# Hybrid two-layer model: decays, copies and the first scan of the state space in another order, its output in two banks, and the factor of the second norms taken from the layer norm's moments

## What was changed

The layer norm ahead of retention and of the state space makes two roots at once: the one of the variance, and the one of the product of both norms, from the same moments, and writes `normal` first and `xn` behind it. The squares, their mean, the second root and the second scaled copy at both openings go, as do the products without use that stood there. In the state space ACT's copies (`take_c(1)`, `bT`, `take_u`) and the second set of decays change places, `rest_rows(0)` moves ahead of two steps of the softplus, the two products of `warmed` go, the first scan stands ahead of the second product, the last pair's rows are both made on DVE, the residual is put in ahead of the last `add`, and the output goes to two banks with the products in order of the feature half. The products without use behind three stages (first attention, retention, state space) go from 4 to 3.

```diff
-def dve_layer_norm(nc, sh, dve, chain, x, x_taken):
+def dve_layer_norm(nc, sh, dve, chain, x, x_taken, root_eps=None):
...
-    nc.vector.tensor_scalar(sh.var_eps[:, :], sh.moments[:, :, 1], LN_EPS, None, ALU.add).then_inc(sh.var_ready, 1)
+    if root_eps is not None:
+        nc.vector.tensor_scalar(sh.var_eps[:, 1, :], sh.moments[:, :, 1], 1.0 + root_eps, root_eps * LN_EPS, ALU.mult, ALU.add)
+    nc.vector.tensor_scalar(sh.var_eps[:, 0, :], sh.moments[:, :, 1], LN_EPS, None, ALU.add).then_inc(sh.var_ready, 1)
     if x_taken:
...
     dve.wait_ge(sh.rstd_ready, sh.norms)
+    if root_eps is not None:
+        sh.roots += 1
+        for j in range(CT):
+            nc.vector.tensor_scalar(sh.normal[:, j, :], sh.x[:, j, :], sh.moments[:, j, 0:1], sh.rstd[:, 1, j:j + 1],
+                                    ALU.subtract, ALU.mult).then_inc(sh.rooted, 1)
     for j in range(CT):
-        nc.vector.tensor_scalar(sh.xn[:, j, :], sh.x[:, j, :], sh.moments[:, j, 0:1], sh.rstd[:, j:j + 1],
+        nc.vector.tensor_scalar(sh.xn[:, j, :], sh.x[:, j, :], sh.moments[:, j, 0:1], sh.rstd[:, 0, j:j + 1],
                                 ALU.subtract, ALU.mult).then_inc(sh.normed, 1)
 
...
-def pool_rstd(nc, sh, pool):
+def pool_rstd(nc, sh, pool, roots=1):
     pool.wait_ge(sh.var_ready, sh.norms + 1)
-    nc.gpsimd.tensor_tensor(sh.rstd[:, :], sh.var_eps[:, :], sh.minus_half[:, 0:CT], ALU.pow).then_inc(sh.rstd_ready, 1)
+    flat = lambda t: t[:, 0:roots, :].rearrange("p a j -> p (a j)")
+    nc.gpsimd.tensor_tensor(flat(sh.rstd), flat(sh.var_eps), sh.minus_half[:, 0:roots * CT], ALU.pow).then_inc(sh.rstd_ready, 1)
 
...
-def pe_normed_features(nc, sh, pe, banks, done):
-
+def pe_normed_features(nc, sh, pe, banks, done, root=False):
+
+    ready, count, src = (sh.rooted, sh.roots, sh.normal) if root else (sh.normed, sh.norms, sh.xn)
     for j in range(CT):
-        pe.wait_ge(sh.normed, CT * (sh.norms - 1) + j + 1)
+        pe.wait_ge(ready, CT * (count - 1) + j + 1)
         for kc in range(KC):
-            last = nc.tensor.transpose(banks[kc][:, j * P:(j + 1) * P], sh.xn[:, j, kc * P:(kc + 1) * P], sh.ident[:, :])
+            last = nc.tensor.transpose(banks[kc][:, j * P:(j + 1) * P], src[:, j, kc * P:(kc + 1) * P], sh.ident[:, :])
             if j == CT - 1:
...
-            pe_stay_busy(nc, sh, zb[:, :, :], 4)
+            pe_stay_busy(nc, sh, zb[:, :, :], 3)
...
-            sh.wait_normed(pe)
-            pe_stay_busy(nc, sh, E[:, 0, :], 2)
-            pe.wait_ge(normed, 1)
-            turn(normal, A, xT_banked)
+            pe_normed_features(nc, sh, pe, (A[:, 0, :], A[:, 1, :]), xT_banked, root=True)
             pe.wait_ge(xT_ready, 1)
             pe.wait_ge(*loads.wqkvg_in)
...
-            pe_stay_busy(nc, sh, A[:, 0, :], 4)
+            pe_stay_busy(nc, sh, A[:, 0, :], 3)
...
-            sh.wait_normed(act)
-            for j in range(CT):
-                last = nc.scalar.activation(square[:, j, :], sh.xn[:, j, :], ACT.Square, accum_out=squares[:, j:j + 1])
-            last.then_inc(sq_done, 1)
...
-            root(1)
...
-            dve.wait_ge(sq_done, 1)
-            mean_square()
-            dve.wait_ge(r_ready, 1)
-            scale_rows(sh.xn)
...
-            sh.wait_normed(pe)
-            pe_stay_busy(nc, sh, spare[:, :, :], 2)
-            pe.wait_ge(normed, 1)
-            pe_features(nc, normal, sh.ident, (x_turned[:, 0, 0, :], x_turned[:, 1, 0, :]), turned)
-            pe_features(nc, sh.xn, sh.ident, (hs_turned[:, 0, :], hs_turned[:, 1, :]), turned)
+            pe_normed_features(nc, sh, pe, (x_turned[:, 0, 0, :], x_turned[:, 1, 0, :]), turned, root=True)
+            pe_normed_features(nc, sh, pe, (hs_turned[:, 0, :], hs_turned[:, 1, :]), turned)
...
-            for _ in range(2):
-                last = nc.tensor.matmul(dbu[1][:, 0, :, :], sh.ident[:, :], sh.xT[:, :, :], start=True, stop=True,
-                                        skip_group_check=True)
-            last.then_inc(warmed, 1)
...
             def add(k):
-                pe.wait_ge(hc_ready, k + 1)
-                if k == PAIRS - 1:
-                    pe.wait_ge(last_hc, 1)
+                pe.wait_ge(hc_ready, min(k + 1, PAIRS - 1))
                 if k == 0:
                     pe.wait_ge(rest_ready, 2)
                 for i in range(2):
+                    if k == PAIRS - 1:
+                        pe.wait_ge(last_hc, i + 1)
                     for m in range(KC):
...
-            for k in range(PAIRS - LAG, PAIRS):
+            for k in range(PAIRS - LAG, PAIRS - 1):
                 add(k)
             pe.wait_ge(dbu_ready, len(direct))
-            pe_residual(nc, sh, b_rows[0][:, :, :])
-            pe.wait_ge(y_ready, 1)
+            for j in range(CT):
+                nc.tensor.matmul(b_rows[j][:, 0, :], sh.ident[:, :], sh.x[:, j, :], start=True, stop=False, skip_group_check=True)
+            add(PAIRS - 1)
             pe.wait_ge(*loads.w_out_in)
-            for j in range(CT):
-                for kc in range(KC):
-                    last = nc.tensor.matmul(b_rows[0][:, j, :], yT[:, kc, j * P:(j + 1) * P], w_out[:, kc, :],
+            for kc in range(KC):
+                pe.wait_ge(y_ready, kc + 1)
+                for j in range(CT):
+                    last = nc.tensor.matmul(b_rows[j][:, 0, :], yT[:, kc, j * P:(j + 1) * P], w_out[:, kc, :],
                                             start=False, stop=kc == KC - 1, skip_group_check=True)
-            last.then_inc(proj_out, 1)
-            pe_stay_busy(nc, sh, spare[:, :, :], 4)
+                    if kc == KC - 1:
+                        last.then_inc(proj_out, 1)
+            pe_stay_busy(nc, sh, spare[:, :, :], 3)
 
         @block.scalar
         def _(act):
-            sh.wait_normed(act)
-            for j in range(CT):
-                last = nc.scalar.activation(square[:, j, :], sh.xn[:, j, :], ACT.Square, accum_out=squares[:, j:j + 1])
-            last.then_inc(sq_done, 1)
...
-            sh.wait_normed(act)
-            for j in range(CT):
-                last = nc.scalar.activation(square[:, j, :], sh.xn[:, j, :], ACT.Square, accum_out=squares[:, j:j + 1])
-            last.then_inc(sq_done, 1)
+            act.wait_ge(sh.var_ready, sh.norms)
...
             take_c(0)
             mid(0)
-            take_c(1)
-            act.wait_ge(bT_done, 1)
-            nc.scalar.activation(bT[:, :, :], b_turned, ACT.Copy).then_inc(bT_ready, 1)
+            nc.scalar.activation(warm[:, :], gated_bias[:, :], ACT.Exp)
...
             decays(0)
+            act.wait_ge(bT_done, 1)
+            nc.scalar.activation(bT[:, :, :], b_turned, ACT.Copy).then_inc(bT_ready, 1)
             for k in range(PAIRS):
+                if k == 0:
+                    take_u()
                 if k + 1 < PAIRS:
                     decays(k + 1)
                 if k == 0:
-                    take_u()
+                    take_c(1)
                 if by_turning(k + 2) and k + 2 < PAIRS:
                     scale(k + 2)
...
-            act_finish(nc, sh, act, [(sh.x[:, :, :], b_rows[0][:, :, :])])
+            act_finish(nc, sh, act, [(sh.x[:, j, :], b_rows[j][:, 0, :]) for j in range(CT)])
...
-            pool.wait_ge(ms_ready, 1)
-            nc.gpsimd.tensor_tensor(rr[:, :], ms[:, :], sh.minus_half[:, 0:CT], ALU.pow).then_inc(r_ready, 1)
             for k in range(PAIRS):
-                i, n = k % DEEP, 2 if k < PAIRS - 1 else 1
+                i, n = k % DEEP, 2 if k < PAIRS - 1 else 0
+                if not n:
+                    continue
...
-            dve.wait_ge(sq_done, 1)
-            nc.vector.tensor_scalar(ms[:, :], squares[:, :], 1.0 / D, EPS, ALU.mult, ALU.add).then_inc(ms_ready, 1)
...
-            dve.wait_ge(r_ready, 1)
-            for j in range(CT):
-                last = nc.vector.tensor_scalar(normal[:, j, :], sh.xn[:, j, :], rr[:, j:j + 1], None, ALU.mult)
-            last.then_inc(normed, 1)
...
+            rest_rows(0)
             link(nc.vector.scalar_tensor_tensor(out=flat(e[:, :, :]), in0=flat(w1[:, :, :]), scalar=-1.0,
                                                 in1=flat(e[:, :, :]), op0=ALU.add, op1=ALU.subtract))
             link(nc.vector.scalar_tensor_tensor(out=flat(e[:, :, :]), in0=flat(mask[:, :, :]), scalar=-1.0,
                                                 in1=flat(e[:, :, :]), op0=ALU.add, op1=ALU.mult))
-            rest_rows(0)
...
-                    dve.wait_ge(warmed, 1)
+                    dve.wait_ge(dt_in, KC)
...
-                if k + 1 in direct and not by_turning(k):
+                if k and k + 1 in direct and not by_turning(k):
                     product(k + 1)
                 scan(k)
+                if k == 0:
+                    product(1)
                 if k + 2 in direct and by_turning(k + 1):
...
-            nc.vector.tensor_tensor(hc[:, i, 1, :, :], state[:, i, 1, :, :],
```

(57 more changed lines are left out.)

## The program it belongs to

```python
def _layernorm(x, axis=-1, eps=1e-05):
    m = jnp.mean(x, axis=axis, keepdims=True)
    v = jnp.var(x, axis=axis, keepdims=True)
    return (x - m) / jnp.sqrt(v + eps)
...
# retention (stage 3 of 8); hidden_states is the layer norm of x
def rmsnorm(x, w, eps=EPS):          # EPS = 1e-05
    return x * lax.rsqrt(jnp.mean(x * x, axis=-1, keepdims=True) + eps) * w
x = rmsnorm(hidden_states, attn_norm_w)
q = short_conv_silu(x @ Wq, conv_wq)
...
# state space (stage 7 of 8); x is the layer norm of the residual
B_SZ, L, D, N, R = (2, 256, 256, 128, 128)
xn = x * jax.lax.rsqrt(jnp.mean(x * x, axis=-1, keepdims=True) + 1e-06) * norm_w
mask = jax.nn.sigmoid((xn @ select_proj_w.T + select_proj_b) * select_gate)
xn = xn * mask
xp = xn @ x_proj_w.T
delta = xp[..., :R]
B_ssm = xp[..., R:R + N]
C_ssm = xp[..., R + N:]
delta = jax.nn.softplus(delta @ dt_proj_w.T + dt_proj_b)
A = -jnp.exp(A_log)

def step(h, inp):
    dt, bt, ct, xt = inp
    h = jnp.exp(dt[:, :, None] * A) * h + (dt * xt)[:, :, None] * bt[:, None, :]
    y = jnp.einsum('bdn,bn->bd', h, ct)
    return (h, y)
...
return (y + x * D_param) @ out_proj_w.T
```

## Where the time went without the edit

| what | value |
|---|---|
| time, median of 2 (735.24 to 737.98) | 736.61 us |
| the profiled execution's own time | 735.07 us |
| its span, slowest core (cores: 727.2 to 733.3) | 733.3 us |
| PE busy | 674.0 us, 92% |
| DVE busy | 511.5 us, 70% |
| ACT busy | 470.2 us, 64% |
| POOL busy | 428.4 us, 58% |
| DVE scans of the state space, 64 | 141.7 us, 2267 ns each, 0.1 idle before |
| granted TensorE clock, 484 to 495 us | 1.00 |
| the same, 175 to 181 us (retention opens) | 0.72 |
| the same, 505 to 512 us and 512 to 522 us | 0.81 and 0.50 |

### Profiler output for the unedited kernel

The page is one execution under the profiler, slowest core; times in us unless marked ns, Lnnn a source line. Parts: engine busy times, 40 slices in busy tenths (PEclk is TensorE's granted clock), DMA queues, the critical chain, the costliest instruction groups (busy, mean ns, idle before and its releaser), DMA issues.

```text
span 733.3 us, 13017 instructions; the slowest of 8 cores (727.2 to 733.3 us)
## 1 busy us (share of the span) xinstructions
PE 674.0 (92%) x4452; PEld 580.8 (79%) x4452; DVE 511.5 (70%) x1026; ACT 470.2 (64%) x1151; POOL 428.4 (58%) x324
## 2 busy tenths in 40 slices
PE   5899999998899999889999999997599999999998
PEld 4788879995568999579889977965488788788687
DVE  3777754554725455578888875446999999999544
ACT  4566356652227565556665646548899999999263
POOL 3544266652217663666666437700689889899583
PEclk9999998999999899999999999998799999999999
DMA  8453036683105557012223503825344454452050
GB/s 253 145 139 118 2 87 175 181 246 106 64 1 149 164 164 255 2 36 73 72 73 90 170 0 96 214 55 172 80 89 96 104 105 96 106 104 73 13 160 16
DMA packets 30868, 79.72 MB, mean 109 GB/s; under 512 B 4449, under 2 KB 5729, under 8 KB 30450
## 3 DMA queue, kind: packets, MB, share of 16 engines
q1 hardware_dynamic: 30802, 78.88, 39.2%
HBM read 78.47 MB, written 0.39 MB: 108 GB/s over the span
## 4 chain that ended last, share of the span: by engine, by line
PE 42%; POOL 25%; DVE 13%; issue 9%; ACT 8%; DMA 2%; SPq 0%; POOLq 0%; DVEq 0%; ACTq 0%
POOL ss_hc L2155 19%; PE f_gu L196 5%; PE f_gu L197 5%; PE f_gu L198 5%; POOL f_w_l L203 3%; PE f_out L196 2%; PE f_out L198 2%; PE f_out L197 2%; ACT a_exps L454 2%; PE a_qk_bank L196 2%; POOL a_probs L496 2%; DVE a_qk L1727 1%; PE a_qk_bank L198 1%; PE a_qk_bank L197 1%; PE a_w_bank L1431 1%
## 5 line engine op out<-in xcount | busy, mean ns | idle before, releaser
L2155 POOL TENSOR_TENSOR ss_hc<-ss_state,ss_crow 128x1024 f32<-128x1024 f32 x64 | 149.1, 2358 | 47.4 <-DVE ss_state L2246 47.4
L203 POOL TENSOR_TENSOR f_w_l<-ffn_inputs,f_w_h 128x768 fp32r<-128x768 f32 x84 | 137.5, 1655 | 46.0 <-ACT f_w_h L742 46.0
L2246 DVE TENSOR_TENSOR_SCAN ss_state<-ss_decay,ss_dbu 128x1024 f32<-128x1024 f32 x64 | 141.7, 2267 | 0.1
L2021 PE MATMUL ss_y<-ss_hc,ident 128*128 128x256 f32 x512 | 120.9, 387 | 6.8 <-DVE ss_rest L2185 5.8
L2021 PEld LDWEIGHTS ss_y<-ss_hc,ident 128*128 128x128 f32 x512 | 96.2, 195 | 19.5 <-issue 6.2
L2110 ACT ACTIVATE ss_decay<-ss_dt,ss_a_neg 128x256 f32<-128x256 f32 x256 | 106.2, 493 | 0.0
L196 PE MATMUL f_gu<-f_x_h,f_w_h 128*128 128x256 f32 x336 | 98.4, 293 | 3.0 <-POOL f_w_l L203 2.2
L197 PE MATMUL f_gu<-f_x_l,f_w_h 128*128 128x256 f32 x336 | 96.0, 286 | 0.0
L198 PE MATMUL f_gu<-f_x_h,f_w_l 128*128 128x256 f32 x336 | 95.8, 285 | 0.0
L203 POOL TENSOR_TENSOR a_w_l<-attn_inputs,a_w_h 128x512 fp32r<-128x512 f32 x48 | 67.7, 1428 | 21.0 <-ACT a_w_h L1584 14.5
L742 ACT ACTIVATE f_w_h<-ffn_inputs 128x768 fp32r<-128x768 f32 x84 | 70.0, 843 | 1.4 <-PE f_out L198 0.4
(11 more groups left out here) (393 smaller groups left out, 1648.6 us busy)
## 6 DMA issues: line engine op xcount, KB each, us to landing
ffn_inputs<-in_f_w SPq DMA_DIRECT2D x84, 384.0 KB, 4.0
ss_crow<-ss_c_rows SPq DMA_DIRECT2D x64, 256.0 KB, 4.1
attn_inputs<-in_a_w SPq DMA_DIRECT2D x16, 640.0 KB, 4.8
attn_inputs<-in_a_w SPq DMA_DIRECT2D x16, 512.0 KB, 4.5
ffn_inputs<-in_f_hot SPq DMA_DIRECT2D x2, 704.0 KB, 11.2
attn_inputs<-in_rt_wqkvg SPq DMA_DIRECT2D x1, 1024.0 KB
attn_inputs<-in_rt_decay SPq DMA_DIRECT2D x1, 1024.0 KB, 11.5
attn_inputs<-in_rt_w_gate SPq DMA_DIRECT2D x1, 768.0 KB, 13.6
```

Of the source, the lines that this page charges most:

```text
L203: return nc.gpsimd.tensor_tensor(low, value, high.bitcast(F32), ALU.subtract)
L2021: last = nc.tensor.matmul(y[:, m, :], sh.ident[:, :], hc[:, k % DEEP, i, m, :], start=k == 0 and i == 0 and m == 0, stop=k == PAIRS - 1 an ...
L2155: nc.gpsimd.tensor_tensor(hc[:, i, 0:n, :, :], state[:, i, 0:n, :, :], crow[:, k % CROWS, 0:n, :].rearrange("p (i a) t -> p i a t", a=1).b ...
L2246: nc.vector.tensor_tensor_scan(state[:, i, :, :, :].rearrange("p i k t -> p (i k t)"), decay[:, i, :, :, :].rearrange("p i k t -> p (i k t)"),
```

## Expected

The scans fill DVE at 2267 ns each and stay; the change acts where no engine streams. Gains of 5.0 + 3.0 + 1.2 = 9.2 us, less 0.7 us for the lower clock, gave 728.1 us, range 724.0 to 732.5.

## On the chip

Run time went down by 0.92%.

The changed kernel takes 730.44 us (median of 11 runs, 727.76 to 736.28) beside 736.59 us for the kernel before (10 runs): 6.15 us less, ratio 0.9908 (95% interval 0.9892 to 0.9924). Faster, by less than 2%. The prediction was 728.1 us in a range of 724.0 to 732.5. The profiled execution has a span of 729.1 us on its slowest core, 719.5 to 729.1 over the eight; before it was 733.3 and 727.2 to 733.3.

The account below looks back on a forecast made before the run.

Parts of the forecast that it names:

- Openings, 2.5 us each: Openings of retention and state space: the chain of squares, mean, root and copy goes, taking 2.5 us off each, 5.0 us.
- Lower clock, 0.7 us allowed: An allowance of 0.7 us, subtracted from the summed gains, for TensorE at the lower clock.
- First scan near 507 in place of 512, 5 us: State space: four decays instead of eight ahead of the copy uT let the first scan start near 507, not 512.03.
- Of 5 us about 3 should stay: State space's first scan: POOL's first hc some 2 us later, additions and turns wait, so about 3 of 5 us stay.
- some 2 us later than now: State space: POOL's first hc comes some 2 us later, as take_c(1) slides and crow loads queue behind their store.
- End: residual ahead of the last additions, net zero: State space's end: the 1.0 us residual moves ahead of the last additions, the halves overlap instead; net zero.
- Three products without use fewer, 0.4 us each: Three stages: a product without use costs 0.9 us in PE's queue; transposes wait 0.4 us of it, 1.2 us together.
- Rival: without the removed products the clock falls at both openings and behind three stages, and eats all: Clock falls there, 2 us each; with crow 3 us later all gains go: about 738.5 us; no chance of its own given.

## Looking back

### Why the prediction came out right, and 2.3 us too low

The main cause of the measured gain is the pair of shortened openings. Second norms taken from the layer norm's moments cut 2.55 us off the way from retention's norm to its first projection (6.51 to 3.96 us) and 2.25 us off the state space's (6.28 to 4.03), and they do so alone: with nothing but that edit the kernel before ran on another chip at a ratio of 0.9907 to itself, and showed the same 3.95 and 4.03 us. The whole change was not timed on that chip, so the two ratios do not say what the rest is worth; by stages it is 1.6 us of 6.0 on the slowest core. The new order of the first scan, the largest single saving (4.85 us), gave back 1.9 us on the median core and 4.3 us of its 4.8 on the slowest core of the profiled execution. That term is where the prediction lost its 2.3 us.

- *Openings, 2.5 us each.* Right: 2.55 and 2.25 us. The root over four columns took 1.01 us where two took 0.70, and one more DVE step came in.
- *Lower clock, 0.7 us allowed.* Right in kind; it took 1.2 us of retention's gain on the median core and 0.4 on the slowest, where it had been low before. At retention's first projections the clock had fallen to 0.50 on five of eight cores, on two of eight before; on the five the first bank's copy came 7.1 to 7.7 us behind the norm in place of 6.0. Whether the change made it fall on more cores is not shown: in seven other traces of the changed kernel and its variants, with nothing put in at this place, it was one to three of eight. With one product without use in the idle microsecond between transposes and projections it was 5.99 us on all eight, in one trace, which is too little to call it a cure. The state space's first projections ran at 1.00.
- *First scan near 507 in place of 512, 5 us.* Right: 16.5 us behind the first projection in place of 21.35.
- *Of 5 us about 3 should stay, since the copy of C's rows slides behind the second decays and all loads of those rows queue behind its store.* The wait is the right one, the term is mis-sized: 0.54 us stayed on the slowest core, which sets the time. On the median core 2.95 us stayed, which is partly luck, as half of what was lost there is a term that the sum did not have. Three things were missing.
  - *The row.* POOL's first product with a row of C (`hc`) is not "some 2 us later than now": behind the norm it starts 0.4 us sooner on the slowest core and 2.9 on the median one. But it starts 9.0 us behind the first scan on the slowest core and 6.6 on the median one, where it was 2.4, since the scan came forward by 7.1 us and the row's landing went back by 2.7 us on the slowest core. With the copy put forward again it was still 3.7 to 7.0 us. The first load takes 3.3 to 6.2 us to land, by core, before and after, and the old start of the scan used to hide it.
  - *The second product.* Moving DVE's second product behind the first scan costs 1.0 us on every core: the second scan starts 4.45 us behind the first in place of 3.46.
  - *The clock.* TensorE stood idle for 7.3 us, its clock was granted at 0.50 (507 to 520 us), and the first addition and the turn behind it took 3.78 and 1.74 us where they take 1.99 and 1.04 at full clock.

  With the first six row loads ahead of the second store the way from the first scan to the tenth fell to 28.3 to 28.9 us on every core (changed kernel 28.9 to 32.1, the kernel before 27.3 to 27.9), ratio 0.985 and 0.987 on two chips. With the row as late but TensorE kept busy by four products without use, an equally late core took 29.2 us in place of 32.1. So of the 4.3 us lost on the slowest core the second product makes 1.0, and the other 3.3 take a late row and a low clock together: either cure, an earlier row or a busy TensorE, takes away about 3 us or more. The low clock was there before as well; the late row put what runs under it on the path.
- *End: residual ahead of the last additions, net zero.* Nearly: `yT` came 0.86 us later, the two banks gave 0.66 back, 0.2 us lost.
- *Three products without use fewer, 0.4 us each.* Right at two ends (0.44 at full clock), 0.78 at the third, where the two banks had brought the norm forward so that nearly all of the fourth product (0.9 us) lay on the path. With four put back at all three ends, and nothing else, those are the times by which the next stages grew.
- *Rival: without the removed products the clock falls at both openings and behind three stages, and eats all.* It did not come: of the two openings only retention's ran low, and the stages behind the removed products became shorter. What did eat the gain on another chip is a different loss. There the kernel with the copy of C's rows put forward came out at 1.0024, with two cores granted 0.81 over most of the scans.

Added up on the profiled slowest core: retention 2.1, the state space 2.6 (2.25 + 4.81 - 4.27 - 0.2), its successor 0.4, the stages behind the first attention and retention 0.4 each: 6.0 us, where the prediction had 8.5. The spans differ by 4.2 only, since on that core the first attention took 94.3 us in place of 92.9 and the second 150.3 in place of 150.0. The first attention was not changed but at its end, and over the traces of this case it lies between 90.1 and 97.9 us, by core. The medians of the timed runs differ by 6.15 us.

The Trainium skill, in "TensorE: Matmul & The Clock Gate", Part 1, says that a gate lets half of the clock's pulses through while the engine has little to do. The trace agrees: 0.50 granted from 507 to 520 us, which is 1.2 in place of 2.4 GHz, with 5.3 of 13 us busy, and groups of instructions 1.7 and 1.9 times as long. The same page knows a third level, 13/16, that a current limit gives to a whole die; the 0.81 on cores 6 and 7 together, with 1.00 on cores 4 and 5 of the same die, agrees in the level but not in the unit: in every trace of this case the long stretches came to pairs of neighbouring cores. No run here isolates what calls them.

### What to carry to other kernels

When a producer is moved to bring one consumer forward, list everything queued behind its other outputs: here a 0.57 us copy moved behind 1.7 us of decays held up a store, 64 loads behind the store in one queue, and at last the very scans that the move was to bring forward. List as well the other inputs of the consumer that is brought forward: a row that took 6.0 us to land was hidden behind the old start of the scan and stood in the open behind the new one. A wait in front of TensorE costs its own length and, where the granted clock is low, a second charge on the instructions behind it: here 1.9 and 1.7 times their time at full clock. Read the slowest core beside the median one: a term that is 1.9 us on the median and 4.3 us on the slowest counts nearer to the latter.

### What was unexpected of the hardware

The same edit, ACT's second copy of C's rows put forward directly behind the first decays in the changed kernel, gave 1.0024 on one chip and 0.9879 on another. The difference lies in stretches of about 140 to 160 us in which TensorE is granted 0.81: in the trace of the second chip the slowest core has two of them, in that of the third no core has one. A mixture stage then takes 77.7 us in place of 71.1, and the scans from the tenth to the last 152.9 in place of 140.55. A loop that DVE bounds with PE at 93% busy (130.75 of 140 us) turns into one that PE bounds as soon as the clock drops by a fifth. In the first of the two traces two cores of a die were in such a stretch (529 to 669 us) and the other two were not, and the scans that followed behind 669 us, in an unchanged loop, ran at the full clock again.
